# Value rows kept twice, 64 partitions apart, and read as 16 rows repeated 8 times

**Profile.** One profiled execution on the slowest core, in us unless ns is written; L12 is line 12 of the kernel. 1 busy time (PEld: TensorE's weight loads), 2 busy tenths in 40 slices (PEclk: granted clock), 3 DMA queues, 4 the chain that ended last, 5 costly groups with the idle time before them and its releaser, 6 DMA issues. The chain is left out here.

```text
span 246.9 us, 3196 instructions; the slowest of 8 cores (239.6 to 246.9 us)
## 1 busy us (share of the span) xinstructions
PE 200.3 (81%) x1052; PEld 130.0 (53%) x1052; DVE 181.6 (74%) x304; ACT 79.2 (32%) x198; POOL 166.1 (67%) x169
## 2 busy tenths in 40 slices
PE   6689993599499768998734987978788969999994
PEld 1367772356266446675423653436275736446843
DVE  1738737796999999999789899999988710459004
ACT  2244373013475211423211210347323133044320
POOL 1506894779697799999986697979999845022000
PEclk9689998559958977999995899999999985999999
DMA  6999435555448955695555255555403010001002
GB/s 149 279 325 338 166 88 134 134 191 197 135 102 182 192 155 129 142 278 167 129 129 171 90 125 131 127 128 134 115 0 86 3 42 0 0 0 45 0 0 85
DMA packets 9440, 31.01 MB, mean 126 GB/s; under 512 B 1168, under 2 KB 2832, under 8 KB 8400
## 3 DMA queue, kind: packets, MB, share of 16 engines
q1 hardware_dynamic: 8560, 26.26, 40.0%
q10 hardware_dynamic: 864, 4.56, 5.6%
HBM read 11.94 MB, written 1.05 MB: 53 GB/s over the span
## 5 line engine op out<-in xcount | busy, mean ns | idle before, releaser
L1005 POOL TENSOR_TENSOR state<-state,pr 128x1024 f32<-128x1024 f32 x32 | 71.8, 2243 | 2.6
L842 DVE TENSOR_TENSOR state<-state,ps_k 128x1024 f32<-128x1024 f32 x32 | 38.8, 1213 | 12.4 <-DMA state<-v_first 6.2
L850 DVE TENSOR_TENSOR_SCAN state<-ps_k,carried,state 128x256 f32<-128x256 f32 x64 | 42.8, 732 | 1.7
L850 DVE TENSOR_TENSOR_SCAN state<-ps_k,c_later,state 128x256 f32<-128x256 f32 x64 | 42.8, 732 | 0.6
L463 PE MATMUL ps_y<-state,c_later 128*32 128x256 f32 x256 | 20.9, 412 | 9.8 <-POOL state L1005 8.0
L1010 POOL TENSOR_TENSOR head_rs<-head_var,minus_half 128x16 f32<-128x16 f32 x8 | 23.3, 2913 | 7.3 <-ACT head_var L682 7.3
L360 PE MATMUL ps_a<-mixed_g,W_Wg 128*128 128x256 f32 x64 | 19.9, 465 | 0.0
L360 PE MATMUL ps_a<-mixed_r,W_Wr 128*128 128x256 f32 x64 | 19.5, 457 | 0.2 <-POOL mixed_r L988 0.2
L360 PE MATMUL ps_k<-mixed_k,W_Wk 128*128 128x256 f32 x64 | 19.1, 450 | 0.4 <-DVE state L850 0.4
L478 PE MATMUL ps_f<-fin_y,c_later 128*128 128x256 f32 x16 | 6.0, 458 | 15.4 <-DVE fin_y L870 15.4
L360 PEld LDWEIGHTS ps_a<-mixed_r,W_Wr 128*128 128x128 f32 x64 | 13.7, 225 | 6.2 <-issue 4.2
(11 more groups left out here) (114 smaller groups left out, 321.9 us busy)
## 6 DMA issues: line engine op xcount, KB each, us to landing
state<-v_first SPq DMA_DIRECT2D x16, 512.0 KB
state<-xxx SPq DMA_DIRECT2D x16, 512.0 KB
W_Wv<-in_Wv ACTq DMA_DIRECT2D x1, 1024.0 KB, 12.0
W_Wk<-in_Wk ACTq DMA_DIRECT2D x1, 1024.0 KB, 9.9
W_Wr<-in_Wr ACTq DMA_DIRECT2D x1, 1024.0 KB, 14.6
W_Wg<-in_Wg ACTq DMA_DIRECT2D x1, 1024.0 KB, 19.2
W_Wo<-in_Wo SPq DMA_DIRECT2D x1, 1024.0 KB, 9.7
W_fWr<-in_fWr SPq DMA_DIRECT2D x1, 1024.0 KB, 10.7
```

The lines of the kernel that those rows point to most:

```text
L842: nc.vector.tensor_tensor(four, four, ps_k[par][:, 0:N].unsqueeze(1).to_broadcast([P, Q, N]), ALU.mult)\
L850: nc.vector.tensor_tensor_scan(column, ps_k[par][:, N:2 * N], column, (s0, carried)[b][:, g, i, q:q + 1], ALU.mult, ALU.add)\
L1005: nc.gpsimd.tensor_tensor(before, before, pr[:, s % 2, :].unsqueeze(1).to_broadcast([P, Q, N]), ALU.mult).then_inc(rs_set, 1)
```

**Starting point.**

| | before |
|---|---|
| time, median of 3 runs | 255.97 us (254.79 to 256.79) |
| the profiled execution | 248.69 us, its span on the slowest core 246.9 us |
| spans of the 8 cores | 239.6 to 246.9 us, mean granted TensorE clock 0.902 to 0.950 |
| busy, share of the span | PE 81%, DVE 74%, POOL 67%, PEld 53%, ACT 32% |
| DVE, L842 (slot times keys) | 32 of 1213 ns mean, 38.8 us |
| DVE, L850 (scans) | 128 of 732 ns mean, 85.6 us in two groups |
| POOL, L1005 (read) | 32 of 2243 ns mean, 71.8 us |
| DMA, L303 (slots) | 32 of 512 KB, 16 from v_first and 16 from xxx |
| DMA, L307 (v_rows) | 32 of 32 KB, landing after 3.7 us (v_first) and 4.4 us (xxx) in the median |

**Task.**

```python
xa = _ln(x, ln1_w, ln1_b)
sx = concatenate([state[:, i0 + 1][:, None], xa[:, :-1]], axis=1) - xa
xxx = xa + sx * maa_x
t = tanh(xxx @ maa_w1).reshape(B, L, 5, -1)
m = einsum('blfd,fdc->blfc', t, maa_w2)       # mw, mk, mv, mr, mg
xw = xa + sx * (maa_w + mw)                   # likewise xk, xv, xr, xg
w = time_decay + tanh(xw @ decay_w1) @ decay_w2
w = exp(-exp(w)).reshape(B, L, H, S)          # H = 32 heads, S = 16
r, k, v = (xr @ Wr.T), (xk @ Wk.T), (xv @ Wv.T)   # each reshaped to B, L, H, S
g = silu(xg @ Wg.T)
def step(s, inp):                             # s0 is B, H, S, S
    k_l, v_l, w_l, r_l = inp
    a = k_l[..., :, None] * v_l[..., None, :]
    out = einsum('bhs,bhst->bht', r_l, faaaa * a + s)
    return a + w_l[..., None] * s, out
_, outs = scan(step, s0, (k, v, w, r))        # over the 512 tokens
# y: outs, normalised per head, times gn_w plus gn_b
x = x + y * g @ Wo.T
xc = _ln(x, ln2_w, ln2_b)                     # xk2, xr2: blends with the token before
rr = sigmoid(xr2 @ fWr.T)
kk = square(relu(xk2 @ fWk.T))
x = x + rr * (kk @ fWv.T)
```

**Modification.** The value channels are put in another order, so that one value projection of 128 columns gives two planes of 64 rows. ScalarE evicts each plane twice, to partitions 0 to 63 and again to 64 to 127: four evictions of 64 x 256 in place of one of 128 x 256. In the first half of the tokens the planes lie in a `v_first` of twice the size, in the second half in `xxx` and in a part of `Wv` that is no longer needed. A slot's DMA then reads 16 rows, eight partitions apart over all 128, and repeats each 8 times, where it read 8 rows, four partitions apart within 32, and repeated each 16 times; bytes and destinations are the same. `v_rows` comes by eight DMAs of 16 rows for each group, four issued after the second slot and four after the third, in place of four of 32 rows after the second. The first two slots of a half wait for plane 0 of all groups, the other two for plane 1. The orders of the key, receptance, decay and output channels and the small constant matrices follow, on the host; the copy ahead of `spread` becomes two copies of 128 columns.

```diff
--- before.py
+++ after.py
@@ -35,6 +35,8 @@
 Q = 4
 SLOTS = HEAD // Q
 BUFS = 6
+PLANES = 2
+COPIES = 2
 LORA = 32
 QUARTERS = P // LORA
 DECAY = 64
@@ -187,7 +189,9 @@
         td, tg = slice(0, DECAY), slice(DECAY, DECAY + LORA)
         mixed = {k: sb(f"mixed_{k}", [P, G, N]) for k in KINDS}
         pr, v_rows = (sb(n, [P, 2, N]) for n in ("pr", "v_rows"))
-        v_all = [sb("v_first", [P, Q, N]), xxx]
+        v_first = sb("v_first", [P, PLANES, Q, N])
+        late_plane = W["Wv"][:, 0:2, :].rearrange("p a (q t) -> p (a q) t", t=N)
+        v_all = [[v_first[:, n, :, :] for n in range(PLANES)], [xxx, late_plane]]
         e_w = sb("e_w", [P, 2, N])
         gate = sb("gate", [P, HALVES, G, N])
 
@@ -281,6 +285,10 @@
         def quarter(t):
             return slice(N // QUARTERS * t, N // QUARTERS * (t + 1))
 
+        def evicted(b, q, plane):
+
+            return PLANES * COPIES * (Q * b + q) + COPIES * (plane + 1)
+
         def value_parts(n):
 
             return [(slice(0, C), n + 1)] if n < ALL - 1 else [(slice(0, C // 2), n + 1), (slice(C // 2, C), n + 2)]
@@ -293,18 +301,21 @@
             def slot(b, g, i):
 
                 s, n = G * b + g, SLOTS * (G * b + g) + i
-                if g == 0 and i == 0:
-                    sp.wait_ge(v_set, G * (b + 1))
+                plane, second = divmod(i, PLANES)
+                if g == 0 and second == 0:
+                    sp.wait_ge(v_set, evicted(b, Q - 1, plane))
                 if n >= BUFS:
                     sp.wait_ge(red_done, n - BUFS + 1)
                     sp.wait_ge(carry_set, min(n - BUFS + 1, G * SLOTS))
-                runs = v_all[b][32 * i + g:32 * i + 32:G, :, :].rearrange("p q t -> p (q t)")
-                repeated = runs.unsqueeze(1).to_broadcast([HG, HEAD, Q * N])
+                runs = v_all[b][plane][G * second + g::HG, :, :].rearrange("p q t -> p (q t)")
+                repeated = runs.unsqueeze(1).to_broadcast([HG * COPIES, HEAD // COPIES, Q * N])
                 sp.dma_start(state[:, n % BUFS, 1:1 + Q * N], repeated).then_inc(v_in[n % BUFS], 16)
                 if i == 1:
                     wait(sp, dv_set, s - 1)
+                if 1 <= i <= PLANES:
                     for q in range(Q):
-                        sp.dma_start(v_rows[32 * q:32 * q + 32, s % 2, :], v_all[b][g::G, q, :])\
+                        row = 32 * q + 16 * (i - 1)
+                        sp.dma_start(v_rows[row:row + 16, s % 2, :], v_all[b][i - 1][g:P // COPIES:G, q, :])\
                             .then_inc(v_rows_in[s % 2], 16)
 
             def value(n):
@@ -438,7 +449,7 @@
                     wait(pe, diag_set, s - 1)
                 else:
                     read = {"v": v_set, "w": e_set, "r": r_set, "g": gate_set}[kind]
-                    dst, done = bank_of(a_banks, read, s + 1), a_full
+                    dst, done = bank_of(a_banks, read, evicted(b, g, 1) if kind == "v" else s + 1), a_full
                 if kind == "g":
                     gate_bank[s] = dst
                 if kind == "w":
@@ -448,7 +459,11 @@
                     if s == 0:
                         pe.wait_ge(big_in["W" + kind], 16)
                     pe.wait_ge(mix_set[kind], G * (b + 1))
-                    last = product(dst[:, 0:N], lambda c: W["W" + kind][:, c, at], lambda c: mixed[kind][:, c, :])
+                    if kind == "v":
+                        weights = lambda c: W["Wv"][:, g, P * c:P * c + P]
+                    else:
+                        weights = lambda c: W["W" + kind][:, c, at]
+                    last = product(dst[:, 0:N], weights, lambda c: mixed[kind][:, c, :])
                 last.then_inc(done, 1)
 
             def reduce(s, i):
@@ -489,7 +504,7 @@
 
             def spread(s):
 
-                pe.wait_ge(rep_set, s + 1)
+                pe.wait_ge(rep_set, TILES * (s + 1))
                 for t in range(TILES):
                     last = nc.tensor.transpose(ps_f[:, P * t:P * t + P], fin_s[:, P * t:P * t + P], ident)
                 last.then_inc(rs_full, 1)
...
@@ -654,7 +670,12 @@
                 s, par = G * b + g, (G * b + g) % 2
                 src = job()[:, 0:N]
                 if kind == "v":
-                    nc.scalar.activation(v_all[b][:, g, :], src, ACT.Copy).then_inc(v_set, 1)
+                    half_p = P // COPIES
+                    for plane in range(PLANES):
+                        for e in range(COPIES):
+                            nc.scalar.activation(v_all[b][plane][half_p * e:half_p * e + half_p, g, :],
+                                                 src[half_p * plane:half_p * plane + half_p, :], ACT.Copy)\
+                                .then_inc(v_set, 1)
                 elif kind == "r":
                     wait(act, rs_set, SLOTS * (s - 1))
                     wait(act, diag_set, s - 1)
@@ -684,9 +705,10 @@
 
             def spread(s):
                 act.wait_ge(hrs_set, s + 1)
-                nc.scalar.activation(fin_s[:, :].rearrange("p (t j h) -> p t j h", t=TILES, j=HEAD),
-                                     head_rs[:, :, :].unsqueeze(2).to_broadcast([P, TILES, HEAD, HG]), ACT.Copy)\
-                    .then_inc(rep_set, 1)
+                for t in range(TILES):
+                    nc.scalar.activation(fin_s[:, P * t:P * t + P].rearrange("p (a h i) -> p a h i", a=Q * PLANES, h=HG),
+                                         head_rs[:, t, :].unsqueeze(1).unsqueeze(3)
+                                         .to_broadcast([P, Q * PLANES, HG, SLOTS // PLANES]), ACT.Copy).then_inc(rep_set, 1)
 
             def gated(s):
                 if s == GROUPS - 1:
...
@@ -860,7 +883,7 @@
 
             def head_sums(s):
                 dve.wait_ge(diag_full, s + 1)
-                dve.wait_ge(v_rows_in[s % 2], 16 * Q * (s // 2 + 1))
+                dve.wait_ge(v_rows_in[s % 2], 16 * PLANES * Q * (s // 2 + 1))
                 nc.vector.tensor_tensor(diag[:, :], ps_f[:, 0:N], v_rows[:, s % 2, :], ALU.mult).then_inc(dv_set, 1)
 
             def sum_y(s):
@@ -1051,9 +1074,11 @@
 
     a = {k.replace("L0_xattn_", ""): np.asarray(v) for k, v in inputs.items()}
 
-    jh = np.arange(C).reshape(G, HG, HEAD).transpose(0, 2, 1).reshape(C)
-
-    by_j = np.arange(C).reshape(G, HG, Q, SLOTS).transpose(2, 3, 1, 0).reshape(C)
+    jh = np.arange(C).reshape(G, HG, Q, PLANES, SLOTS // PLANES).transpose(0, 2, 3, 1, 4).reshape(C)
+
+    eh = np.arange(C).reshape(G, HG, COPIES, HEAD // COPIES).transpose(0, 2, 1, 3).reshape(C)
+
+    by_j = np.arange(C).reshape(G, HG, Q, PLANES, SLOTS // PLANES).transpose(2, 3, 1, 4, 0).reshape(C)
 
     def chunks(w):
         return w.reshape(-1, P, w.shape[1]).transpose(1, 0, 2)
...
@@ -1091,7 +1118,8 @@
         own = {
             "x": a["x"][b],
             "states": channel_major(ctx_rows[[1, 0]]),
-            "s0": ctx_rows[2:2 + HEAD].reshape(G, P, Q, SLOTS).transpose(1, 0, 3, 2),
+            "s0": ctx_rows[2:2 + HEAD].reshape(G, HG, COPIES, HEAD // COPIES, Q, SLOTS).transpose(0, 2, 1, 3, 4, 5)
+            .reshape(G, P, Q, SLOTS).transpose(1, 0, 3, 2),
         }
         parts = {**shared, **own}
         together = {name: np.concatenate([parts.pop(n).reshape(P, -1) for n in names], axis=1)
```

More of the change, by code:

```diff
@@ L583, in mix @@
                     return
-                wait(act, {"v": v_set, "k": k_full, "r": r_set, "g": gate_set}[kind], G * b)
+                wait(act, {"v": v_set, "k": k_full, "r": r_set, "g": gate_set}[kind],
+                         (PLANES * COPIES if kind == "v" else 1) * G * b)
                 act.wait_ge(d_full, number)
@@ L818, in mix @@
                 else:
-                    wait(dve, {"v": v_set, "k": k_full, "r": r_set, "g": gate_set}[kind], G * b)
+                    wait(dve, {"v": v_set, "k": k_full, "r": r_set, "g": gate_set}[kind],
+                         (PLANES * COPIES if kind == "v" else 1) * G * b)
                 src = job()
@@ L1065, in stacked_mix @@
         return np.concatenate([a["maa_w2"][first:last].transpose(1, 0, 2)] * (P // LORA))
-    vectors = dict(a, faaaa=a["faaaa"].reshape(C), gn_w=a["gn_w"][jh], gn_b=a["gn_b"][jh])
+    vectors = dict(a, faaaa=a["faaaa"].reshape(C)[eh],
+                   time_decay=a["time_decay"].reshape(C)[eh], gn_w=a["gn_w"][jh], gn_b=a["gn_b"][jh])
     eye, row, col = np.eye(P, dtype=np.float32), np.arange(P)[:, None], np.arange(P)[None, :]
-    same_head = (row % HG == col % HG).astype(np.float32)
+    head_of_row, head_of_col, head_of_p = row % 16 // 2, col % 16 // 2, row // 8 % HG
+    same_head = (head_of_row == head_of_col).astype(np.float32)
     shared = {
@@ L1074 @@
         "dec1": chunks(a["decay_w1"]),
-        "second": a["decay_w2"],
+        "second": a["decay_w2"][:, eh],
         "mix_rg": stacked_mix(KINDS.index("r"), len(KINDS)), "mix_wkv": stacked_mix(0, KINDS.index("r")),
         "ident": eye,
-        "sel_r": np.stack([(np.arange(32)[None, :] == HG * i + row // HEAD) for i in range(SLOTS)], axis=1)
```

(9 more changed lines are left out.)

**After the run.** The kernel now needs 3.7% less time.

| | before | after |
|---|---|---|
| time, median of 6 runs each | 255.38 us | 253.50 us |
| ratio, disturbed runs left out | | 0.963 (95% interval 0.9578 to 0.9682) |
| the runs behind the ratio | 249.12, 249.72 us | 240.09, 240.28 us |
| span of the median core | 244.6 us | 237.2 us |
| VectorE starts its first slot, median core of the profiles | 37.3 us | 36.5 us |

A forecast was written before the change was run, and what follows sets the result against it. VectorE's work on the slots was taken to set the pace, its 9.0 us of slot waits bounding the direct gain. 1.2 + 1.0 + 1.5 - 0.7 = 3.0 us took 256.0 to 253.0 us, range 249.5 to 257.0.

The forecast's parts named there:

- 2.0 us for the transfer: Each slot's DMA: with 16 source rows on 16 engines in place of 8, a slot lands about 2 us earlier.
- The start, 1.2 us: VectorE's first slot: 1.2 us gained of 4.84, as the fade, its other condition, can end as late as 37.4 us.
- the 1.1 us put on the fade: Ahead of the first slot: four evictions in place of one, 0.37 us each at most, delay the fade up to 1.1 us.
- The later waits, 2.5 us of 4.2: VectorE's gaps after the first slot: 1.0 us gained of 1.4 in the first half, 1.5 of 2.8 in the second.
- The charge of 0.7 us for evictions and v_rows: Loss of 0.7 us for 24 more ScalarE evictions, mostly in idle time, and twice as many v_rows issues on SyncE.
- The way to a slower end: Slots land as before; additions delay awaited slots some 0.4 us in each of eight groups: 259 us; chance 0.13 of over 1% slower.

**Why the direction was right and the size was not.**

The main cause: a slot's transfer, the DMA that fills 512 KB of the state with value rows, runs on 16 DMA engines in place of 8 (DMA share 0.86 in place of 0.51) and takes 2.72 us in place of 4.00. VectorE's 9.0 us of waits for slots went to none on the core shown, and it reached the last slot at 184.8 us in place of 189.0 in the median core. With everything of the change in place but the slots read from 8 rows, placed as before, packets, transfer and waits were those of before and the median core spanned 245.0 us, before 244.6. The second part of the gain, 2.9 us, lies behind the last slot: there TensorE's granted clock no longer fell.

- *Mechanism.* The prediction held that 8 source rows occupy 8 engines and that 16 rows would occupy 16. The packet records agree: 7.9 and 13.7 packets in flight. Its 2.0 us for the transfer assumed packets of unchanged length and all 16 engines busy throughout; the mean packet went from 246 to 291 ns, so the transfer took 2.72 us and a slot alone on the queue gained 1.3 us, not 2. That the place of the rows matters as well was not in the prediction: 8 rows twice as far apart took 5.29 us.
- *The start, 1.2 us.* Measured 0.8 us in the median core (37.3 to 36.5 us). As foretold the fade, the other condition of the first slot, took over as the wait that ends last on three of six cores (on the core shown it ends at 35.86 us and the multiplication starts at 35.99); on the other three the slot still comes last, after a wait of 2.9 to 3.4 us. The price was another one than the 1.1 us put on the fade: in the median core the fade ended 0.4 us later, while the slot was worked on 4.8 us after its issue in place of 6.7, but issued at 31.6 us in place of 30.6. Why the issue came later was not tried.
- *The later waits, 2.5 us of 4.2.* Too small. From the first slot to the last it took 151.3 us before and 148.0 us after, 3.3 us less, and the later waits for slots vanished, to 0.4 us at most, instead of shrinking. The longest of them on the core shown had been 1.4 us, about the 1.3 us that a slot gained. Part of it was lost again: the later waits for the fade grew from 0.65 to 2.5 us in the median core.
- *The charge of 0.7 us for evictions and v_rows.* Nearly nothing of it was paid. All of the additions together, with slots as before, gave 245.0 us against 244.6; taking the four further v_rows transfers of a group away from the changed kernel gave 236.4 us against 237.2, and the kernel before with v_rows in eight spanned 243.5 against 244.6.
- *The end, missing from the sum.* This is the step that failed most: the prediction's sum stops at the last slot and so puts what follows at nothing, without a reason. From the last slot to the end the kernel took 55.9 us in the median core before and 53.0 us after, and the change touches almost none of that work. Six of the eight cores before were granted a clock of about 0.6 of 2.4 GHz from 200 to 208 us, that is mostly the lower level of 1.2 GHz; ahead of the fall TensorE had waited 0.89, 0.61 and 0.75 us around its last reductions on the core shown. After, the first of these waits was 0.20 us, as VectorE no longer waited 0.67 us for the last slot, and on the six undisturbed cores the clock stayed at 1.00. Products of zeros put into those three gaps of the kernel before kept the clock at 1.00 and gave 52.9 us for the end, 2.7 us for the median core. Two cores before kept their clock with waits of the same length, so the trace doesn't say which wait tips it; that filling them keeps the clock is shown. That the faster slot keeps it is borne out by counting: over the profiles of all kernels without filled gaps, the clock fell in the 16 us from the last slot on 20 of 26 undisturbed cores with slots from 8 rows, and on 1 of 14 with slots from 16. The first wait alone was not filled.
- *The sum.* 0.8 + 3.3 + 2.9 = 7.0 us by the median core of the profiles, where 3.0 were forecast. The time is that of the slowest core, and it gained about 9 us (249.4 to 240.2): before, the cores of the profiled run lay between 239.6 and 246.9 us, and the two at 240 us were those whose clock did not fall at the end; after, in the two runs behind the ratio, all lay between 235.8 and 238.5 us. That the plain median after, 253.50 us, lies so near the forecast 253.0 is luck: the runs behind the ratio show three times the gain that was forecast.
- *The way to a slower end.* It held that slots land as before and the additions delay them. The transfer of 2.72 us refutes its first half, and with slots as before the additions cost 0.4 us in the median core, not 3. They are dear only when slots are slower: with the same additions and a transfer of 5.29 us the kernel took 274 us, as each issue of v_rows then held the queue for 2.05 us in place of 0.59.

**What to carry to other kernels.**

Read the DMA share of a transfer that is alone on its queue: near one half, as the 0.51 here, it is spread over half the engines, and a longer outermost dimension of its source can shorten it at the same bytes (4.00 to 2.72 us). Where an engine is busy with short waits for such transfers, a small cut of the transfer can remove the waits wholly (here waits of up to 1.4 us, with transfers 1.3 us shorter), so price them as gone and not as shortened, and look at what the engine waits for then, here the fade. Look behind the stage as well: a wait of TensorE just ahead of the last dense stretch can cost more in granted clock than in waiting (here some 0.7 us of waiting went together with 2.9 us of the end).

**What the runs showed of the hardware.**

- 8 rows 4 partitions apart were read at 246 ns a 4 KB packet in the mean, 8 rows 8 partitions apart at 305 ns, both by 8 engines (7.9 and 7.4 packets in flight). The Trainium skill, in "SBUF — State Buffer", section "Door 1: The DMA port swizzle (why `[64,N]` ≈ `[32,N]`)", picks the port of a partition by bits 2 to 4 and 6 of its number; by that the first 8 rows lie on 8 ports and the second on 4. The packets agree with it, though nothing here shows a port.
- With 16 rows 8 partitions apart over all 128, and 16 engines (13.7 packets in flight), a packet took 291 ns: twice the engines gave a transfer 1.47 times as fast (4.00 to 2.72 us), not twice.
- When slots took 5.29 us, SyncE's issue of a 16 KB transfer rose from 0.59 to 2.05 us in the median, and eight of them in a group in place of four of 32 KB took the median core's span from 252.6 to 270.0 us; with slots of 4.00 us the same doubling cost nothing (243.5 against 244.6 us).
